# Weighted sums of the second half in array quarters, softmax by tile, and layer-norm work spread over ScalarE and GpSimd

### Which function is being tuned?

```python
# x: (128 graphs, 64 nodes, 384), adj: (128, 64, 64) of 0 and 1
hi_t = x @ W1[:384] + dep_emb @ W1[384:] + W1_b      # by node i (and edge type)
hj_t = x @ W2[:384] + dep_emb @ W2[384:] + W2_b      # by node j
A = softmax(where(adj != 0, sum(hi_t * hj_t, -1), -1e9), axis=2)
h = relu((A @ x) @ gcn_w + gcn_b)
y = x + h @ Wo_w + Wo_b
out = (y - mean(y)) / sqrt(var(y) + 1e-5)
```

### What was edited?

- The second group's weighted sums are made on array quarters as the first group's are. They land in other banks, so that of `row_ps` two banks must be free ahead of the last chunk.
- The output tiles 0 to 2 of the second group are summed in other banks than before (`last_out_ps`), and the first group's last output tile is cut into five matmuls ahead of the weighted sums and four behind them.
- The second group's softmax is made for tiles 0 and 1, tile 2, and tile 3 apart; y of tile 3 comes after the first output tile, and its row term is read from PSUM.
- In the last stage two tiles, where it was one, have their mean from the residual's own sum and their variance from a squared pass on ScalarE. The norms of tile 3 of the first group and tile 1 of the second move to GpSimd. The residual and statistics of the first group's tile 3 move behind the second group's split of h.
- At the start, two of the three low parts of `w2T` are made on VectorE (before: one), the low part of `w1T` for chunk 1 ahead of the high part of `w2T` for chunk 1, the high part of `xT` for chunk 0 on VectorE, and the high parts of `m`'s extra columns on ScalarE.

```diff
-        first_h_ps = (front_ps[:, 0:2, 0:TOK // 2], front_ps[:, 2:4, 0:TOK // 2], row_ps[:, 2:4, 0:TOK // 2])
+        h_ps = [(front_ps[:, 0:2, 0:TOK // 2], front_ps[:, 2:4, 0:TOK // 2], row_ps[:, r:r + 2, 0:TOK // 2])
+                for r in (2, 0)]
+        last_out_ps = (front_ps[:, 2, 0:HID], front_ps[:, 3, 0:HID], row_ps[:, 2, 0:HID])
...
-            for e in range(KC - 1):
-
-                pool.wait_ge(w2_hi_ready, e + 1)
-                nc.gpsimd.tensor_tensor(w2T_lo[:, e, 0:width(e)], w2T_sb[:, e, 0:width(e)],
-                                        w2T_hi[:, e, 0:width(e)].bitcast(F32), ALU.subtract).then_inc(w2_lo_ready, 1)
+            pool.wait_ge(w2_hi_ready, 1)
+            nc.gpsimd.tensor_tensor(w2T_lo[:, 0, 0:HID], w2T_sb[:, 0, 0:HID], w2T_hi[:, 0, 0:HID].bitcast(F32),
+                                    ALU.subtract).then_inc(first_w2_lo_ready, 1)
...
+            def pool_norm(g, t):
+                nc.gpsimd.tensor_scalar(normed[g][:, t, :], res[:, t, :], mean_var[:, t, 0:1], rstd[:, t:t + 1],
+                                        ALU.subtract, ALU.mult).then_inc(pool_norm_done, 1)
+
             for n in range(TILES):
+                pool.wait_ge(aggr_ready, n + 1)
+                nc.gpsimd.tensor_scalar(var_eps[:, n:n + 1], mean_var[:, n, 1:2], LN_EPS, None,
+                                        ALU.add).then_inc(var_ready, 1)
                 pool.wait_ge(var_ready, n + 1)
                 nc.gpsimd.tensor_tensor(rstd[:, n:n + 1], var_eps[:, n:n + 1], minus_half[:, n:n + 1],
                                         ALU.pow).then_inc(rstd_ready, 1)
                 pool.wait_ge(rstd_ready, n + 1)
-                nc.gpsimd.tensor_scalar(shift[:, n:n + 1], mean_var[:, n, 0:1], rstd[:, n:n + 1], -1.0, ALU.mult,
-                                        ALU.mult).then_inc(shift_ready, 1)
-
-            for n in range(TILES, ACT_NORMS):
-                t = n % TILES
-                pool.wait_ge(last_rstd_ready, n - TILES + 1)
-                nc.gpsimd.tensor_scalar(shift[:, t:t + 1], mean_var[:, t, 0:1], rstd[:, t:t + 1], -1.0, ALU.mult,
-                                        ALU.mult).then_inc(last_shift_ready, 1)
+                if n < TILES - 1:
+                    nc.gpsimd.tensor_scalar(shift[:, n:n + 1], mean_var[:, n, 0:1], rstd[:, n:n + 1], -1.0, ALU.mult,
+                                            ALU.mult).then_inc(shift_ready, 1)
+                else:
+                    pool_norm(0, n)
+
+            pool.wait_ge(last_rstd_ready, 1)
+            nc.gpsimd.tensor_scalar(shift[:, 0:1], mean_var[:, 0, 0:1], rstd[:, 0:1], -1.0, ALU.mult,
+                                    ALU.mult).then_inc(last_shift_ready, 1)
+            pool.wait_ge(last_rstd_ready, 2)
+            pool_norm(GROUPS - 1, 1)
...
-            act.wait_ge(x0_in[0], 16)
-            nc.scalar.activation(xT_hi[0][:, 0, :], xT_sb[0][:, 0, :], ACT.Identity).then_inc(x_hi_ready[0], 1)
+            columns = (slice(0, 1), slice(1, KC))
             for k in range(KC):
                 act.wait_ge(gcn_in[k], 16)
                 nc.scalar.activation(gcn_hi[:, k, 0:HID], gcn_sb[:, k, :], ACT.Identity).then_inc(gcn_hi_ready, 1)
+                if k == 0:
+                    for c in columns:
+                        act.wait_ge(m_ps_done, c.stop)
+                        nc.scalar.activation(gcn_hi[:, c, HID:HID + 1], m_ps[:, c, HID:HID + 1],
+                                             ACT.Identity).then_inc(row_hi_ready, 1)
...
-            exp_part(0)
+            exp_part(0, range(TILES))
             z_part(1, 1)
             z_part(1, 2)
             y_tile(1, 0)
             y_tile(1, 1)
             relu_part(0)
             y_tile(1, 2)
+            exp_part(1, range(TILES - 1))
+
+            act.wait_ge(row_ready, 4)
             y_tile(1, 3)
-            exp_part(1)
+            exp_part(1, (TILES - 1,))
             act.wait_ge(act_warmed, 1)
             nc.scalar.activation(act_warm[:], ones[:, 0:1], ACT.Sqrt).then_inc(act_warmed, 1)
+            norm_tile(0)
             attnT_part(1)
-            norm_tile(0)
             relu_part(1)
-            for n in range(1, TILES):
+            for n in range(1, TILES - 1):
                 norm_tile(n)
-            summed_deviation(TILES)
-            for n in range(TILES + 1, ACT_NORMS):
-                deviation(n)
-            for n in range(TILES, ACT_NORMS):
-                norm_tile(n)
-            for n in range(ACT_NORMS, GROUPS * TILES):
+            for n in range(TILES, TILES + SUMMED):
+                summed_deviation(n)
+            norm_tile(TILES)
+            for n in range(TILES + SUMMED, GROUPS * TILES):
                 deviation(n)
...
-            for e in range(KC):
-                dve.wait_ge(w2_in[e], 16)
-                nc.vector.tensor_copy(w2T_hi[:, e, 0:width(e)], w2T_sb[:, e, 0:width(e)]).then_inc(w2_hi_ready, 1)
-                if e == KC - 1:
-                    dve.wait_ge(w2_hi_ready, KC)
-                    nc.vector.tensor_tensor(w2T_lo[:, e, :], w2T_sb[:, e, :], w2T_hi[:, e, :].bitcast(F32),
-                                            ALU.subtract).then_inc(last_w2_lo_ready, 1)
+            def w1_low(e):
                 dve.wait_ge(w1_hi_ready, e + 1)
                 nc.vector.tensor_tensor(w1T_lo[:, e, :], w1T_sb[:, e, :], w1T_hi[:, e, :].bitcast(F32),
                                         ALU.subtract).then_inc(w1_lo_ready, 1)
-                if e == 0:
-
-                    dve.wait_ge(w2e_emb_in, 16)
-                    for c in range(KC):
-                        nc.vector.scalar_tensor_tensor(out=products[:, c * DEP:(c + 1) * DEP], in0=w2e_emb_sb[:, c, :],
-                                                       scalar=1.0, in1=emb1_row, op0=ALU.mult, op1=ALU.mult,
-                                                       accum_out=w2T_sb[:, c, HID:HID + 1]).then_inc(c2_ready, 1)
-                    dve.wait_ge(c2_ready, KC)
-                    dve.wait_ge(pad_zeroed, 1)
+
+            def w2_high(e):
+                dve.wait_ge(w2_in[e], 16)
+                nc.vector.tensor_copy(w2T_hi[:, e, 0:width(e)], w2T_sb[:, e, 0:width(e)]).then_inc(w2_hi_ready, 1)
+
+            def w2_low(e):
+                dve.wait_ge(w2_hi_ready, e + 1)
+                nc.vector.tensor_tensor(w2T_lo[:, e, :], w2T_sb[:, e, :], w2T_hi[:, e, :].bitcast(F32),
+                                        ALU.subtract).then_inc(w2_lo_ready, 1)
+
+            w2_high(0)
+            w1_low(0)
+            dve.wait_ge(w2e_emb_in, 16)
+            for c in range(KC):
+                nc.vector.scalar_tensor_tensor(out=products[:, c * DEP:(c + 1) * DEP], in0=w2e_emb_sb[:, c, :], scalar=1.0,
+                                               in1=emb1_row, op0=ALU.mult, op1=ALU.mult,
+                                               accum_out=w2T_sb[:, c, HID:HID + 1]).then_inc(c2_ready, 1)
+            w1_low(1)
+            dve.wait_ge(c2_ready, KC)
+            dve.wait_ge(pad_zeroed, 1)
+            for e in range(1, KC):
+                w2_high(e)
+                w2_low(e)
+            w1_low(KC - 1)
+
             def x0_high(k):
                 dve.wait_ge(x0_in[k], 16)
                 nc.vector.tensor_copy(xT_hi[0][:, k, :], xT_sb[0][:, k, :]).then_inc(x_hi_ready[0], 1)
@@ -598,13 +623,10 @@
                 nc.vector.tensor_tensor(xT_lo[0][:, k, :], xT_sb[0][:, k, :], xT_hi[0][:, k, :].bitcast(F32),
                                         ALU.subtract).then_inc(x_lo_ready[0], 1)
 
+            x0_high(0)
             x0_low(0)
 
-            columns = (slice(0, 1), slice(1, KC))
-            for i, c in enumerate(columns):
-                dve.wait_ge(m_ps_done, c.stop)
-                nc.vector.tensor_copy(gcn_hi[:, c, HID:HID + 1], m_ps[:, c, HID:HID + 1]).then_inc(row_hi_ready, 1)
-            for i, c in enumerate(columns):
+            for i, c in enumerate((slice(0, 1), slice(1, KC))):
...
+            def mask_tiles(tiles, row_column):
+
+                nc.vector.tensor_scalar(row_term[:, tiles], row_column, c1c2[:, 0:1], None, ALU.add).then_inc(row_ready, 1)
+                dve.wait_ge(row_ready, 1 + max(tiles.stop - 1, 1))
+                for t in range(tiles.start, tiles.stop):
                     nc.vector.scalar_tensor_tensor(out=masked[:, t, :], in0=adj_sb[:, 1, t, :], scalar=row_term[:, t:t + 1],
                                                    in1=row_mask[:, t, :], op0=ALU.mult, op1=ALU.add).then_inc(masked_ready, 1)
-                    if t % 2 == 1:
-                        max_part(t + 2, slice(t - 1, t + 1))
+                max_part(1 + tiles.stop, tiles)
...
+                residual(n)
                 tile_stats(n)
-                if n >= 1:
-                    variance(n - 1)
-
-            residual(0)
-            attn_part(1)
+                aggregate(n)
+
             layer_norm(0)
-            for n in range(1, TILES):
-                layer_norm(n)
```

(170 more changed lines are left out.)

39 lines of the change are left out of this document (20 added, 19 removed).

### What does the profiler show before the change?

The page is one execution under the profiler, slowest core; times in us unless marked ns, Lnnn a source line. Parts: engine busy times, 40 slices in busy tenths (PEclk is TensorE's granted clock), DMA queues, the critical chain, the costliest instruction groups (busy, mean ns, idle before and its releaser), DMA issues.

```text
span 65.2 us, 1342 instructions; the slowest of 8 cores (63.9 to 65.2 us)
## 1 busy us (share of the span) xinstructions
PE 57.8 (89%) x484; PEld 53.5 (82%) x484; DVE 41.1 (63%) x126; ACT 33.0 (51%) x70; POOL 27.2 (42%) x37
## 2 busy tenths in 40 slices
PE   3999749999999999999999999999999999998000
PEld 3999627989998888898889899999999999997000
DVE  1024129989998930029369509955799999699930
ACT  0562014357079952740654389033993679878100
POOL 5508007399039999800009997000002786011000
PEclk9999999999999999999999999999999999999995
DMA  0799799999899897100000000000000030460662
GB/s 0 205 230 194 192 302 330 290 330 364 249 354 336 231 197 295 75 0 5 0 10 0 5 0 10 0 0 0 0 0 0 0 121 0 147 214 37 211 216 50
DMA packets 4535, 8.48 MB, mean 130 GB/s; under 512 B 621, under 2 KB 3502, under 8 KB 4526
## 3 DMA queue, kind: packets, MB, share of 16 engines
q1 hardware_dynamic: 4016, 7.83, 39.7%
q10 hardware_dynamic: 510, 0.53, 2.9%
HBM read 6.79 MB, written 1.57 MB: 128 GB/s over the span
## 4 chain that ended last, share of the span: by engine, by line
PE 72%; DMA 11%; DVE 9%; ACTq 1%; issue 1%; DVEq 0%
DMA w1e_emb_sb<-in_w1e_emb_dram 11%; PE row_ps L938 10%; PE row_ps L940 10%; PE row_ps L939 10%; PE front_ps L1043 5%; PE front_ps L1056 4%; PE row_ps L959 4%; PE front_ps L940 3%; PE row_ps L963 3%; PE row_ps L968 3%; PE front_ps L938 3%; PE front_ps L939 3%; DVE stats L793 2%; PE front_ps L1072 2%; DVE res L788 2%; DVE normed L825 1%
## 5 line engine op out<-in xcount | busy, mean ns | idle before, releaser
L381 POOL TENSOR_TENSOR xb<-xb,wo_b_sb 128x384 f32<-128x384 f32 x8 | 8.1, 1041 | 6.7 <-DVE attn L665 6.7
L395 POOL TENSOR_TENSOR rstd<-var_eps,minus_half 128x1 f32<-128x1 f32 x4 | 2.3, 572 | 10.2 <-DVE var_eps L762 10.2
L429 ACT ACTIVATE y_sb<-row_ps 128x386 f32<-128x386 f32 x8 | 3.6, 492 | 4.8 <-PE row_ps L940 4.8
L575 DVE CAST w2T_hi<-w2T_sb 128x386 fp32r<-128x386 f32 (+1 forms) x3 | 1.8, 616 | 6.0 <-DMA w2T_sb<-in_w21T_dram 6.0
L945 PE MATMUL front_ps<-ones 128*128 128x128 f32 x20 | 4.5, 423 | 1.0 <-DVE ones L568 1.0
L945 PEld LDWEIGHTS front_ps<-ones 128*128 128x128 f32 x20 | 4.3, 331 | 1.0 <-DVE ones L568 1.0
L364 POOL TENSOR_TENSOR w2T_lo<-w2T_sb,w2T_hi 128x384 fp32r<-128x384 f32 (+1 forms) x2 | 2.6, 1303 | 6.0 <-DVE w2T_hi L575 6.0
L373 POOL TENSOR_TENSOR xT_lo<-xT_sb,xT_hi 128x512 fp32r<-128x512 f32 x3 | 3.8, 1297 | 2.7 <-ACT xT_hi L443 2.7
L719 DVE TENSOR_TENSOR h_lo<-h_sb,h_hi 128x512 fp32r<-128x512 f32 x6 | 4.8, 809 | 0.3
L938 PE MATMUL row_ps<-wo_hi,h_hi 128*128 128x384 f32 (+1 forms) x15 | 4.9, 328 | 0.0
L940 PE MATMUL row_ps<-wo_hi,h_lo 128*128 128x384 f32 (+1 forms) x15 | 4.9, 324 | 0.0
(11 more groups left out here) (152 smaller groups left out, 168.1 us busy)
## 6 DMA issues: line engine op xcount, KB each, us to landing
xb<-in_xn_dram SPq DMA_DIRECT2D x2, 768.0 KB, 14.2
out_dram<-normed SPq DMA_DIRECT2D x7, 192.0 KB, 2.3
xT_sb<-in_xT_dram SPq DMA_DIRECT2D x3, 256.0 KB, 8.2
xT_sb<-in_xT_dram SPq DMA_DIRECT2D x1, 768.0 KB, 9.6
w1T_sb<-in_w21T_dram SPq DMA_DIRECT2D x3, 192.0 KB, 4.9
gcn_sb<-in_gcn_w_dram SPq DMA_DIRECT2D x3, 192.0 KB, 8.3
normed<-in_w2n_dram SPq DMA_DIRECT2D x1, 576.0 KB, 7.8
wo_sb<-in_wo_w_dram SPq DMA_DIRECT2D x1, 576.0 KB, 11.8
```

Source lines behind the costliest of these rows:

```text
L381: nc.gpsimd.tensor_tensor(xb[g][:, t, :], xb[g][:, t, :], wo_b_sb[:], ALU.add).then_inc(xb_ready, 1)
L429: nc.scalar.activation(y_sb[g][:, t, :], row_ps[:, t, 0:YW], ACT.Identity).then_inc(y_ready, 1)
```

### How fast was the old version?

| what | before |
|---|---|
| time, median of 3 runs | 68.53 us (67.23 to 70.17) |
| profiled execution: its own time | 67.02 us |
| its span, slowest core; all cores | 65.2 us; 63.9 to 65.2 us |
| busy: PE, DVE, ACT, POOL | 57.8, 41.1, 33.0, 27.2 us |
| chain that ended last, by engine | PE 72%, DMA 11%, DVE 9% |
| 40.0 to 50.8 us: PE, DVE, ACT, POOL busy | 10.8, 8.87, 5.34, 0.89 us |
| 50.8 to 56.1 us: PE, DVE, ACT, POOL busy | 5.3, 4.56, 4.57, 3.46 us |
| 56.1 to 65.2 us: PE, DVE, ACT, POOL busy | 4.05, 6.07, 3.67, 0.53 us |

### Faster or slower?

Change in run time: +2.1%.

| what | before | after |
|---|---|---|
| time, median of 10 runs each | 67.32 us (66.72 to 72.59) | 68.53 us (68.03 to 71.65) |
| ratio after / before, 95% interval | | **1.0211 [1.0156, 1.0266]** |
| profiled execution: its own time; spans of the cores | 67.02 us; 63.9 to 65.2 us | 69.5 us; 64.8 to 67.7 us |

In some executions of either kernel one die runs at a lower clock (up to 72.59 us before), and the ratio leaves out these and all that lie more than 1.5% above the fastest of their kernel. It is clearly above 1; whether it is above 1.02 the interval does not tell.

The account below looks back on a forecast made before the run. The prediction took TensorE until 56.1 us, then VectorE's residuals and statistics, to bound the second half. 0.8 us off the end, 0.5 us onto the start: 0.3 us off, taken as 0.4, from 68.53 to 68.1 us, range 66.7 to 69.2.

Parts of the forecast that it names:

- TensorE saves 1.3 us in the second group's weighted sums: Second group's weighted sums on TensorE: 2.68 us in 24 instructions become about 1.4 us in quarters, saving about 1.3 us.
- The split of h ends 1.1 us earlier: Second group's split of h: it should end about 1.1 us earlier, at 54.5 instead of 55.6 us.
- 0.3 us are won at VectorE's first residual of the second group: VectorE after the split: reaches this residual at about 55.8 us, where it had waited until 56.12 for TensorE.
- 0.5 us in its tail: VectorE's tail: loses statistics and aggregate (0.73 us), gains an accumulator read and a mean (about 0.2 us); 0.5 us won.
- The softmax by tile costs nothing: Second group's softmax, made by tile: no cost, since the transposes before had slack.
- The start gives back 0.5 us: Start: w1T's low part (0.55 us) ahead of w2T's high part for chunk 1 moves m and all behind by about 0.5 us.
- What comes after the last norm stays as it is: End of the kernel, behind the last norm: the prediction gives this stretch no term in its sum.
- The way to the other side: GpSimd's norm of the first group's tile 3: 1 us late, with 0.5 us at the start, gives 69.2 us.

### Why was the prediction wrong?

The forecast was a small gain, 68.1 us from 68.53. On the chip the change made the kernel 2.1% slower: 68.53 us against 67.32 in alternating runs, ratio 1.0211 [1.0156, 1.0266]. That the changed kernel's time lies inside the forecast range, 66.7 to 69.2 us, is luck: the range started from 68.53 us for the kernel before, a median of three executions (67.23 to 70.17), and this kernel's ten executions beside the changed one had a median of 67.32.

**The main cause: one store moved into the last ones.** The second group's tile 1 is now normed on GpSimd, which takes 1.68 us and ends 0.43 us before the last norm of the kernel (core 5: 60.91 and 61.34 us). Its 192 KB store, that of tile 2 behind it, and the two halves of tile 3 (576 KB in all) are thus issued within some 0.9 us (core 0: 60.56, 60.93, 60.98 and 61.41 us) instead of about 2.6 us. From the last norm to the end of the span the cores need 3.9 to 5.0 us, where the kernel before needed 2.3 to 2.8 us. With the same kernel and this one store left out, the ratio was 1.0066 [1.0017, 1.0115]; with the old start as well (the splits of the weights and of x in the order and on the engines of before), the pair is 1.0238 [1.0116, 1.0361] with the store and 1.0005 [0.9952, 1.0058] without. The members of each pair ran on different chips, each against the kernel before on its own, and a kernel with less to store may gain something by that alone (it wasn't tried on the kernel before). But the same norm on GpSimd in the kernel before, where its store goes out 1.9 us ahead of the end of the last norm, costs nothing: 0.9974 [0.9940, 1.0009]. So neither the engine's slowness nor the bytes, which that kernel stores too, are dear, only the place. Issuing this store last of SyncE's (1.0211 [1.0096, 1.0325]) or from ScalarE's queue (1.0167 [1.0060, 1.0273]) left the loss standing.

Point by point:

- **TensorE saves 1.3 us in the second group's weighted sums: right, and a little large.** They took 1.56 us where they had taken 2.68, so 1.1 us.
- **The split of h ends 1.1 us earlier: right.** It ended 1.0 us earlier, counted from the first y product.
- **0.3 us are won at VectorE's first residual of the second group, and 0.5 us in its tail: right, and a little large.** Measured: 0.3 and 0.35 us. Up to the last norm every core won 0.67 us (49.1 to 48.45 us), against 0.8 forecast.
- **The softmax by tile costs nothing: nothing speaks against it.** All cores won their 0.67 us with it in place; it was not tried alone.
- **The start gives back 0.5 us: wrong.** With the new start alone on the kernel before the ratio was 1.0013 [0.9975, 1.0050]. The low part of w1T does stand ahead of the cast of w2T, but it does not delay it. Core 5 after, timeline of DVE (start us, us, instruction, idle time before it in brackets):
```profile
7.17 0.55 DVE L590 TENSOR_TENSOR w1T_lo<-w1T_sb,w1T_hi 128x384 fp32r<-128x384 f32 x1
...
8.83 0.36 DVE L595 CAST w2T_hi<-w2T_sb 128x386 fp32r<-128x386 f32 x1 [1.10 <-DMA w2T_sb<-in_w21T_dram]
```
  The low part ran at 7.17, and VectorE then still waited 1.10 us for the data of w2T. In the kernel before VectorE had stood idle for 2.51 us ahead of this cast, for its DMA. An operation of 0.55 us fits into such a gap for nothing. I had read the wait as TensorE's want of the cast, and not asked what VectorE itself was waiting for.
- **What comes after the last norm stays as it is: wrong, and this decided the sign.** The sum stopped at the last norm, put this term at nothing without a reason, and took for granted that the end follows at the old distance. It follows 1.3 to 2.6 us later than that, core by core.
- **The way to the other side, GpSimd's norm of the first group's last tile running late: the wrong one of its two norms.** It took 1.67 us and ended at 58.09, before the residual that had to wait for it at 58.31. It did hold up the shift for the next tile until 58.17, but it sets no end. The other norm, which the forecast did not name, did.

**Two forms of the loss.** On some cores the transfer engines are full for a while. Windows of core 0 after (window, its length, then PE, PEld, DVE, ACT and POOL busy, clock, DMA share, GB/s):
```profile
61.50:62.50 1.00, 0.00 (x0) 0.00 (x0) 0.00 (x0) 0.00 (x0) 0.00 (x0) 0.50 1.03 365
62.50:63.50 1.00, 0.00 (x0) 0.00 (x0) 0.00 (x0) 0.00 (x0) 0.00 (x0) 0.50 0.61 198
63.50:64.50 1.00, 0.00 (x0) 0.00 (x0) 0.00 (x0) 0.00 (x0) 0.00 (x0) 0.50 0.03 5
```
This core had the shortest span, 64.8 us. In its fullest microsecond it moved 365 GB/s. The Trainium skill (DMA: Bandwidth & Descriptors, Specifications) gives a limit of about 358 GB/s for one core's share of the memory; the trace comes out 2% above that, in a window whose DMA share reads 1.03. But the bytes are not all of it: in the last 1.3 us of the span almost nothing moves. On others an issue itself takes 1.3 to 1.6 us in place of 0.33, and the transfer engines are not full behind it. Windows of core 5 after:
```profile
62.00:63.00 1.00, 0.00 (x0) 0.00 (x0) 0.00 (x0) 0.00 (x0) 0.00 (x0) 0.73 0.62 209
63.00:64.00 1.00, 0.00 (x0) 0.00 (x0) 0.00 (x0) 0.00 (x0) 0.00 (x0) 0.50 0.56 194
64.00:65.00 1.00, 0.00 (x0) 0.00 (x0) 0.00 (x0) 0.00 (x0) 0.00 (x0) 0.50 0.25 82
65.00:66.00 1.00, 0.00 (x0) 0.00 (x0) 0.00 (x0) 0.00 (x0) 0.00 (x0) 0.50 0.13 42
```
SyncE's last store, half of tile 3, is issued only at 62.98, 1.6 us after the last norm ended, and the end moves with it.

**What both forms have in common: a packet of instructions among the stores.** The transfer engines also bring in the core's own instructions. The page lists these packets as `q14 instruction` (8 KB each) and `q8 instruction` (16 KB each), and near the end of the kernels one of 8 KB takes 0.3 to 1.8 us. DMA packets of core 2 after, started between 62.9 and 63.1 us, then between 63.1 and 64.6 us (packets, MB, share of 16 engines):
```profile
q1 hardware_dynamic: 58, 0.03, 52.4%
q14 instruction: 1, 0.01, 20.9%
...
q1 hardware_dynamic: 10, 0.01, 2.1%
```
20.9% of 16 engines over 0.2 us is one engine for 0.67 us: this packet runs from 62.96 to 63.63 us. All other rows of the stores have started by 63.08; the last eight, of 768 bytes each, start from 63.63 on, when it has ended, and the span ends at 64.9. On all eight cores after, rows of the output have still to start when the last such packet ends, and on none in either profile of the kernel before. The count of such cores follows the loss: eight of eight with the store issued last (1.0211) or with the old start (1.0238), five with it on ScalarE's queue (1.0167), four with the norm on ScalarE (1.0101), one with the store left out (1.0066, the core with 4.6 us behind its last norm), one with the old start as well (1.0005, the core with 4.3 us), and one each in the kernel before with the norm on GpSimd (0.9974) and with the new start (1.0013). The crowding and the packet go together: it starts 1.6 to 2.1 us behind the last norm after and 1.5 to 1.9 before, but by then the stores were nearly through before (of the store packets that start behind the last norm, 95% had started within 1.2 to 1.6 us), and after they were not (2.1 to 3.7 us).

The long issues stand beside such packets too. On core 5 after, the issue at 61.32 ends at 62.93, and a packet that starts at 61.06 and ends at 62.81 is this one (DMA packets started between 61.0 and 61.2 us; 54.6% of 16 engines over 0.2 us is 1.75 us):
```profile
q14 instruction: 1, 0.01, 54.6%
```
In the seven kernels with the new end, 44 of the 48 issues of 0.5 us or more end 0.12 to 0.16 us after a packet of 8 KB, and the other four 0.4 us after one of 16 KB. That the packets hold the stores back is read from these coincidences; no run moved a packet.

**Why no gain is left even without the store.** With store and new start both gone, the median core ended its span at 63.5 us against 64.3 for the kernel before on the same chip, and 0.4 us sooner in the mean over the executions (63.8 against 64.2): a gain is there. But one core had an issue of 1.38 us and ended at 64.9 (slowest before: 64.7), and the device time is that of the slowest of eight; over the executions the slowest ended at 64.9 against 64.8. Norming tile 1 on ScalarE brought back only half (1.0101 [1.0021, 1.0182]), since its reciprocal still stands late in VectorE's order and its store goes out 1.1 us before the last norm.

**What stays open:** what sets the time at which the packets of instructions come, and why the same 8 KB take 0.3 us on one core and 1.8 us on another. Also why the granted clock of one or two cores fell to 0.66 to 0.91 between 8 and 16 us in three profiles (the changed kernel, and it with tile 1's store left out or moved to ScalarE's queue). All three have the new start, but of the eight others, which stayed at 0.92 or more, three have it too, and alone it cost nothing (1.0013).

### What carries over to other kernels?

Carry the sum through to the last byte stored: for each output tile, write down when it is normed, which store stands behind it in its queue, and how many bytes then fall into the last 2 us. A slower engine may take a tile off a busy one for nothing, as long as its store still goes out well ahead of the last ones: 1.9 us ahead of the end of the last norm cost nothing here, 1.1 us about 1%, 0.4 us about 2%. Look at the time from the last norm to the end on every core, and at the packets of instructions in it. And before an operation put ahead of another is counted as a delay, look at whether the other already waits for data longer than that.

### What did the runs show of the hardware that I had not expected?

- **The issue of a store can take 1 to 1.7 us instead of 0.33.** In the kernel before, whose last four stores stand over about 2.6 us, the longest issue was 0.67 to 0.81 us (1.02 with tile 1's norm on GpSimd in it, over 1.9 us); in the seven kernels with the new end it was 1.12 to 1.71 us. With two queues in use, one in each was long (1.71 and 1.39 us). The Trainium skill (DMA: Bandwidth & Descriptors, "Issuing engines are not separate DMA queues") says that DMAs initiated on several engines at once "will only save the time on the sequencer it takes to initiate the DMA". The run with tile 1's store on ScalarE's queue agrees, at 1.0167 against 1.0211 with all on SyncE's, and intervals that overlap; on its core 0 the two long issues end together (62.62 and 62.63 us).
- **A packet of the core's own instructions can hold rows of a store back.** One of 8 KB takes 0.3 to 1.8 us of one transfer engine; on core 2 after, the last eight rows start at 63.63 us, when it ends, 0.55 us behind all others.
- **GpSimd's norm is 3.5 times VectorE's.** 1.68 us against 0.48 for the same operation on 128x384, with two scalars per partition; ScalarE took 0.71. The Trainium skill (GPSIMD Engine Reference, "Engine selection") calls GpSimd roughly line-rate for one input; here it is not, and the measurement decides.
- **In the profiles before and after all eight cores agree on the compute, not on the drain.** From first y product to last norm they lie within 0.06 us of each other, and from the last norm to the end within 1.2 us. In other profiles the compute differs more, by up to 0.6 us (with the store left out and the old start).
